# A transformer's attention with queries and keys split in place and turned by DMA

### What is the reference?

```python
q = rms_norm(einsum('btd,ndh->btnh', x, q_kernel), q_norm_scale)     # 16 heads of 128
k = rms_norm(einsum('bsd,kdh->bskh', x, kv_kernel[0]), k_norm_scale) # 8 heads: 2 query heads share one
q, k = apply_rope(q, positions), apply_rope(k, positions)
mask = (j <= i) & (i - j < 128)
logits = where(mask, einsum('btkgh,bskh->bkgts', qg * ATTN_SCALE, k), min)
enc = einsum('bkgts,bskh->btkgh', softmax(logits), v)
out = einsum('btnh,nhd->btd', enc, out_kernel)
# then: MoE of 8 experts (top 2) + shared; second layer: attention of 32 heads of 8, SwiGLU with a Hadamard transform
```

### What was edited?

The transposes of queries and keys on TensorE go, and with them two of the uses of the PSUM bank `misc` in each unit. ScalarE now makes the high half from the rotated values in SBUF, before they are turned, and VectorE the low half; both lie side by side in a new buffer `qkn`, one place per row tile. The sync engine waits for the low half and issues one DMA transpose per row tile, of six 128x128 float16 blocks (192 KB), from `qkn` to `qk`. The scores wait for both of a unit's transfers, the next high half waits for the transfer that reads its place, and VectorE waits for its own low half before it writes new rotary products.

```diff
 for _item in ORDER:
     _uses = []
     if _item[0] == "at0":
-        _uses = [("t1", _item[1] - 1, _t) for _t in range(TT) if 1 <= _item[1] <= 16]
-        _uses += [_m for _m in MID_AT0.get(_item[1], []) if _m[0] in MISC_KINDS]
+        _uses = [_m for _m in MID_AT0.get(_item[1], []) if _m[0] in MISC_KINDS]
     elif _item[0] in MISC_KINDS:
         _uses = [_item]
     for _k in _uses:
         MISC[_k] = len(MISC) + 1
-        if _k[0] in ("t1", "q1", "k1", "v1", "at"):
+        if _k[0] in ("q1", "k1", "v1", "at"):
             _hi += 1
             MISC_HI[_k] = _hi
 NPAIR = B // 2
...
         qml = sb("qml", [P, 4, DC * T], F16)
         ctt = sb("ctt", [17, 2, T], F16)
         small = sb("small", [P, 512], F32)
+        qkn = sb("qkn", [P, TT, 2, 3, HD], F16)
         NARENA = 24 * 256
         arena = sb("arena", [P, NARENA], F32)
         farena = sb("farena", [P, 2048], F32)
...
             return found
 
 
-        ra, rb, qkh, qkl, smx, pth, ptl, ench, encl = carve(arena,
-            [(768, F32), (768, F32), (768, F16), (768, F16), (2 * 768, F32), (384, F16), (384, F16),
+        ra, rb, qk, smx, pth, ptl, ench, encl = carve(arena,
+            [(768, F32), (768, F32), (2 * 768, F16), (2 * 768, F32), (384, F16), (384, F16),
              (256, F16), (256, F16)])
         ra = ra.rearrange("p (t k h) -> p t k h", t=TT, k=3)
         rb = rb.rearrange("p (t k h) -> p t k h", t=TT, k=3)
-        qkh = qkh.rearrange("p (y k n) -> p y k n", y=2, k=3)
-        qkl = qkl.rearrange("p (y k n) -> p y k n", y=2, k=3)
+        qk = qk.rearrange("p (y w k n) -> p y w k n", y=2, w=2, k=3)
+        qkh, qkl = qk[:, :, 0], qk[:, :, 1]
         smx = smx.rearrange("p (y k n) -> p y k n", y=2, k=2)
         pth = pth.rearrange("p (k n) -> p k n", k=6)
         ptl = ptl.rearrange("p (k n) -> p k n", k=6)
...
         rope_sum = signal("rope_sum", 2 * U0)
         qk_rstd = signal("qk_rstd", 2 * U0)
         k_norm = signal("k_norm", 2 * U0)
+        qk_hi_done = signal("qk_hi_done", 2 * U0)
+        qk_lo_done = signal("qk_lo_done", 2 * U0)
+        qk_turned = [signal(f"qk_turned{t}", U0, 16) for t in range(TT)]
         s_mm = signal("s_mm", 2 * U0)
         s_max = signal("s_max", 4 * U0)
         s_shift = signal("s_shift", U0)
...
 
         passed_pool = sem("passed_pool")
         passed_dve = sem("passed_dve")
+        passed_sp = sem("passed_sp")
 
         with nc.Block() as block:
             @block.sync
...
                         sp.dma_start(gate[:, s], gates_dram[2 * i + s, l * 512:(l + 1) * 512]
                                      .rearrange("(k n) -> k n", k=2).partition_broadcast(P)).then_inc(ld_g[s].handle, 16)
 
+                    def turn(e, t):
+
+                        sp.wait_ge(qk_lo_done.handle, qk_lo_done.count(i, 2 * e + t + 1))
+                        sp.sem_inc(passed_sp, 1)
+                        if t == 0:
+                            sp.wait_ge(s_mm.handle, s_mm.count(i, 2 * (e - 1)))
+                            sp.sem_inc(passed_sp, 1)
+                        sp.dma_start_transpose(qk[:, e % 2, :, :, t * P:(t + 1) * P].rearrange("p w k n -> p (w k) n"),
+                                               qkn[:, t].rearrange("p w k n -> p (w k n)"))\
+                          .then_inc(qk_turned[t].handle, 16)
+
                     for s in range(2):
                         load_gates(0, s)
+                    for e in range(11):
+                        for t in range(TT):
+                            turn(e, t)
                     for s in range(2):
+                        if s == 1:
+                            for e in range(11, U0):
+                                for t in range(TT):
+                                    turn(e, t)
 
                         sp.wait_ge(o_read.handle, o_read.count(i, n_o(0, s)))
                         sp.dma_start(xin[:, s], x_in[2 * i + 2 + s].rearrange("(t p) d -> p t d", p=P))\
...
                     if t is None:
                         return hth[:, s, c, :], htl[:, s, c, :]
                     return hth[:, s, c, t * P:(t + 1) * P], htl[:, s, c, t * P:(t + 1) * P]
-
-                def qk_turn(e, t):
-
-                    misc_begin(("t1", e, t))
-                    wait(k_norm, 2 * e + t + 1)
-                    for k in range(3):
-                        last = nc.tensor.transpose(misc[:, k * P:(k + 1) * P], ra[:, t, k, :], ident)
-                    last.then_inc(misc_mm.handle, 1)
 
                 def qkv(e, t):
                     s, g = divmod(e % U0, NKV)
...
 
                 def scores(e):
 
-                    wait(misc_free, MISC[("t1", e, 1)])
+                    for t in range(TT):
+                        wait(qk_turned[t], e + 1)
                     wait(s_max, 4 * e)
                     y = e % 2
                     for k in range(2):
...
                         p_turn(u - 3, 0)
                     if 0 <= u - 2 < U0:
                         scores(u - 2)
-                    if 0 <= u - 1 < U0:
-                        qk_turn(u - 1, 0)
                     if 0 < u < U0:
                         qkv(u, 0)
-                    if 0 <= u - 1 < U0:
-                        qk_turn(u - 1, 1)
                     if 0 <= u - 3 < U0:
                         p_turn(u - 3, 1)
                     if 0 < u < U0:
...
                     nc.scalar.activation(dst, src, ACT.Copy, scale=scale).then_inc(misc_hi.handle, 1)
 
                 def qk_hi(e, t):
-                    copy_hi(qkh[:, e % 2, :, t * P:(t + 1) * P], misc[:, 0:3 * P].rearrange("p (k n) -> p k n", k=3),
-                            ("t1", e, t), 1.0 / WS)
+                    wait(k_norm, 2 * e + t + 1)
+                    wait(qk_turned[t], e)
+                    nc.scalar.activation(qkn[:, t, 0], ra[:, t], ACT.Copy, scale=1.0 / WS)\
+                        .then_inc(qk_hi_done.handle, 1)
 
                 def p_hi(e, b):
                     lo, hi = ((0, 2), (2, 6))[b]
...
                     return n, lambda: nc.vector.tensor_tensor(into, tmp, base, ALU.add)
 
                 def qk_lo(e, t):
-                    c = slice(t * P, (t + 1) * P)
-                    split_lo(qkl[:, e % 2, :, c], misc[:, 0:3 * P].rearrange("p (k n) -> p k n", k=3),
-                             qkh[:, e % 2, :, c], ("t1", e, t), 1.0 / WS)
+                    wait(qk_hi_done, 2 * e + t + 1)
+                    nc.vector.scalar_tensor_tensor(out=qkn[:, t, 1], in0=ra[:, t], scalar=1.0 / WS, in1=qkn[:, t, 0],
+                                                   op0=ALU.mult, op1=ALU.subtract).then_inc(qk_lo_done.handle, 1)
 
                 def p_lo(e, b):
                     lo, hi = ((0, 2), (2, 6))[b]
...
                                                    scalar=1.0 / WS, in1=vh0[:, e % 4, t, :],
                                                    op0=ALU.mult, op1=ALU.subtract)
                     src = bank[t][:, 0:3 * P].rearrange("p (k h) -> p k h", k=3)
+                    wait(qk_lo_done, 2 * (e - 1) + t + 1)
+                    dve.sem_inc(passed_dve, 1)
                     nc.vector.tensor_tensor(ra[:, t], src, ropec[:, t], ALU.mult)
                     hh = HD // 2
                     nc.vector.tensor_tensor(rb[:, t, :, 0:hh], src[:, :, hh:HD], ropes[:, t, :, 0:hh], ALU.mult)
```

### What does the profiler show before the change?

One profiled execution on the slowest core, in us unless ns is written; L12 is line 12 of the kernel. 1 busy time (PEld: TensorE's weight loads), 2 busy tenths in 40 slices (PEclk: granted clock), 3 DMA queues, 4 the chain that ended last, 5 costly groups with the idle time before them and its releaser, 6 DMA issues.

```text
span 3269.3 us, 78370 instructions
## 1 busy us (share of the span) xinstructions
PE 2867.4 (88%) x24744; PEld 2142.8 (66%) x24744; DVE 2571.9 (79%) x8707; ACT 1912.5 (58%) x7033; POOL 830.2 (25%) x1263
## 2 busy tenths in 40 slices
PE   2889988899888998889988899888998899988998
PEld 1556775568655686567766677566775577755777
DVE  7886769868698686986779777797778967689676
ACT  3763747537485384744747456573656736576274
POOL 0432025320252203421044210442014420143202
PEclk6999689997899979998699987999879996799978
DMA  7000000000000000000000000000000000000000
GB/s 258 8 5 8 5 9 8 8 5 5 15 1 8 8 2 15 5 4 8 2 15 5 5 8 2 15 5 8 5 2 15 5 8 5 5 12 5 8 5 8
DMA packets 18689, 43.34 MB, mean 13 GB/s; under 512 B 1683, under 2 KB 11027, under 8 KB 17844
## 3 DMA queue, kind: packets, MB, share of 16 engines
q1 hardware_dynamic: 18230, 37.82, 3.5%
HBM read 33.55 MB, written 4.26 MB: 12 GB/s over the span
## 4 chain that ended last, share of the span: by engine, by line
PE 37%; DVE 29%; issue 18%; ACT 10%; POOL 3%; DVEq 1%; POOLq 0%; ACTq 0%
PE bank L623 10%; PE bank L625 9%; PE bank L624 9%; ACT arena L1011 6%; PE bank L843 5%; DVE arena L1224 3%; DVE arena L1181 3%; DVE arena L1199 2%; DVE arena L1242 2%; POOL farena L1155 2%; DVE arena L1213 2%; DVE arena L1210 2%; DVE arena L1212 2%; DVE vl L1206 2%; PE bank L637 1%
## 5 line engine op out<-in xcount | busy, mean ns | idle before, releaser
L1155 POOL TENSOR_TENSOR farena<-farena 128x256 f16<-128x256 f32 x352 | 237.4, 676 | 1058.8 <-ACT farena L1068 1058.8
L1011 ACT ACTIVATE arena<-arena,small 128x128 f32<-128x128 f32 (+1 forms) x1024 | 450.8, 444 | 75.6 <-DVE small L1309 74.8
L623 PE MATMUL bank<-hth,whi 128*128 128x256 f16 x1536 | 423.8, 276 | 0.0
L624 PE MATMUL bank<-htl,whi 128*128 128x256 f16 x1536 | 422.6, 275 | 0.0
L625 PE MATMUL bank<-hth,wlo 128*128 128x256 f16 x1536 | 422.0, 275 | 0.0
L1059 ACT ACTIVATE farena<-bank 128x256 f32<-128x256 f32 x352 | 134.3, 381 | 476.3 <-PE bank L625 389.4
L1304 DVE CUSTOM_DVE_ANT_0 arena<-bank,con 128x128 f32<-128x128 f32 (+1 forms) x1024 | 307.9, 354 | 49.0 <-PE bank L625 33.0
L843 PE MATMUL bank<-con,arena 128*128 128x128 f32 x1536 | 315.3, 377 | 25.5 <-ACT arena L1011 25.3
L1315 DVE TENSOR_TENSOR arena<-bank,arena 128x512 f16<-128x512 f32 x384 | 250.6, 684 | 99.2 <-ACT arena L1017 98.2
L1017 ACT ACTIVATE arena<-bank 128x512 f16<-128x512 f32 x384 | 222.1, 588 | 176.5 <-PE bank L843 176.0
L623 PE MATMUL bank<-k1h,qmh 32*128 32x128 f16 (+1 forms) x1024 | 284.8, 291 | 35.4 <-DVE small L1304 18.7
(11 more groups left out here) (185 smaller groups left out, 8712.7 us busy)
## 6 DMA issues: line engine op xcount, KB each, us to landing
arena<-in_wall_dram SPq DMA_DIRECT2D x16, 730.0 KB, 6.3
gate<-gates_dram SPq DMA_DIRECT2D x32, 256.0 KB, 3.6
xin<-in_x_dram SPq DMA_DIRECT2D x18, 256.0 KB, 2.7
out_dram<-xs SPq DMA_DIRECT2D x16, 256.0 KB, 2.2
whi<-in_wmod_dram SPq DMA_DIRECT2D x2, 1536.0 KB, 10.0
farena<-in_wall_dram SPq DMA_DIRECT2D x4, 730.0 KB, 6.5
wlo<-in_w2t_dram SPq DMA_DIRECT2D x1, 1024.0 KB, 4.8
con<-in_con_dram SPq DMA_DIRECT2D x1, 456.0 KB, 12.3
```

Source lines behind the costliest of these rows:

```text
L623: nc.tensor.matmul(dst, lhs[0], rhs[0], start=start, stop=False, skip_group_check=skip)
L624: nc.tensor.matmul(dst, lhs[0], rhs[1], start=False, stop=False, skip_group_check=skip)
L1011: nc.scalar.activation(a, a, ACT.Exp, bias=nb1[:, y, 4 * t + j:4 * t + j + 1], accum_out=sum1[:, s, t, 4 * gr + j:4 * gr + j + 1])\
L1155: nc.gpsimd.tensor_tensor(fl[:, z, :], fa[:, z, :], fh[:, z, :], ALU.subtract)\
```

### What were the times without the change?

| what | value |
|---|---|
| measured time, median of 3 runs | 3250.91 us (3247.67 to 3272.6) |
| profiled execution, span | 3269.3 us |
| TensorE busy | 2867.4 us (88%) |
| VectorE busy | 2571.9 us (79%) |
| ScalarE busy | 1912.5 us (58%) |
| GpSimd busy | 830.2 us (25%) |
| transposes of queries and keys on TensorE (L651) | 768, 142.8 us busy; idle before them 166.4 us |
| share of DMA queue q1 | 3.5% |

### What did the forecast say?

The prediction took VectorE to bound the first attention, with a transfer added inside its loop. 120 loops at 1.8 us gave 216 us, plus 24 us for meeting GpSimd: 3251 + 240 = 3490 us, range 3340 to 3760.

### Did it help?

Change in run time: +5.7%.

The changed kernel takes 3438.9 us (median of 4 runs, 3436.4 to 3448.5) against 3249.3 us before: 190 us more, a ratio of 1.057 (95% interval 1.054 to 1.060).

The account below looks back on a forecast made before the run.

Parts of the forecast that it names:

- VectorE was the bound: In the first attention VectorE is busy 18.26 of 18.50 us, so at best a unit stays near 8.2 us.
- a loop of 6.0 us: First attention's loop without the transfer: 8.24 - 0.91 - 0.90 - 0.4 = 6.0 us; transfer time beyond 2.2 us lengthens the unit.
- The landing: From VectorE's low half to the transfer's landing 4.0 us was taken, making the unit 10.0 us, 1.8 us more.
- The meeting of VectorE and GpSimd: VectorE's low half, with both sources in SBUF, may meet GpSimd's sums: 0.2 us a unit, 24 us.
- 15 units a pass: About 15 loops in each of 8 passes of the first attention each lose 1.8 us: 216 us.

### Why was the prediction right, and which of its terms were not?

The main cause is the place of the wait, not the work that was moved. The first attention is a pipeline of 16 units in each of 8 passes, and the change puts a DMA transfer between VectorE's low half of a unit and TensorE's matmuls for its scores: 3.07 us from one to the other (median) where 0.91 us had done. TensorE runs its instructions in order and meets the scores ahead of the projection that feeds ScalarE and VectorE. So it idles some 2 us a unit, its clock falls behind most of these gaps, and VectorE, which had been full in the units of 8.24 us, waits for the projection. With only the projection put ahead of the scores, and all transfers kept, the kernel took 3331 us instead of 3439: 108 of the 190 us came back.

- **That VectorE was the bound and little could be won by taking work from TensorE: right.** Before, VectorE was busy 18.26 of 18.50 us in two units. With the projection ahead of the scores and the low half at its old speed TensorE was busy 71 us less in the stage than before, and the kernel still took 3303 us, 1.4% more than before.
- **That a unit is a loop of 6.0 us plus the time from the low half to the scores: right.** The prediction took 6.0 us for TensorE's scores and projection, ScalarE's squares and VectorE's products, without the transfer. The changed kernel's units at full clock took 9.42 us; without the 3.07 us to the scores and the 0.43 us of the slower low half, 5.9 us are left. With TensorE kept busy in the gap a unit took 9.32 us, and the same sum gives 5.9.
- **The landing was mis-sized.** The prediction took 4.0 us from low half to scores, an estimate above its slowest row of a transfer; it is 3.07, of which 1.21 is the issue. With that alone the loop gives 9.1 us a unit where 10.0 were forecast.
- **The clock was missing from the sum.** After idling 2.0 to 2.7 us for a transfer, TensorE ran part of the scores and the next projection at the lower of its two levels, 1.2 GHz: 0.43 us for 512 columns instead of 0.22. The projection lies in the same loop, so the unit grows with it. Of 32 units with the same gap of 2.0 us, 23 ran at a granted clock of 0.84 or 0.85 and took 10.7 to 11.2 us, and 9 kept 1.00 and took 9.4 us; what decides between them is not shown. Eight matmuls of no use in each gap kept the clock at 1.00 in all 32, took 78 us off the stage and 58 us off the kernel. The Trainium skill's page "TensorE: Matmul & The Clock Gate", section "HAM oscillation — how this bites in real kernels", describes a kernel in which TensorE waits for a DMA in every step of a loop and starts each next step at the lower clock. The trace agrees for most units, and with gaps of 2.0 to 2.7 us, shorter than the waits of 3 to 5 us in that kernel.
- **The meeting of VectorE and GpSimd was mis-sized for a unit, and near in the sum.** The prediction added 0.2 us a unit, 24 us in all. It is 0.43 us (0.98 us against 0.55), 47 us of VectorE's busy time. With the first source in PSUM the changed kernel took 26 us less, and the one with the projection ahead of the scores 28 us less; the other 20 us of busy time were hidden or lost elsewhere. In the 109 low halves that began while GpSimd's addition of the rotary products ran, the end came 0.41 to 0.42 us after that of the addition. In the 20 that began before it, the low half kept its 0.55 us and the addition took 1.24 us instead of 1.00. With one source in PSUM neither was slowed. The Trainium skill's page "SBUF — State Buffer", section "SBUF: two separate sides", says that of a VectorE instruction with two inputs in SBUF and a GpSimd instruction that reads SBUF, the one that starts first shuts the other out for the whole of its length. The trace agrees on who waits; the low half ended somewhat sooner behind the addition than the 0.55 us that it takes alone.
- **Not every unit pays.** The prediction counted 15 units a pass, all of 8.24 us before. Only five were, the sixth to the tenth; the others took 6.6 to 10.7 us. Of the 184 us, these five intervals in eight passes hold 104, and the first three of a pass, where the pipeline fills, 65. The remaining seven, where VectorE also has norms and routing, hold 16: the last four, for example, took 9.41, 10.20, 10.73 and 9.41 us on average after, and 9.46, 10.08, 9.72 and 9.34 before.

So the total, 240 us forecast and 190 measured, came out close in part by luck: terms that were too large (the landing, the number of units that pay) met one that was missing (the clock). With the clock kept up by the matmuls in the gap, the stage was 106 us longer than before, under half of what the forecast had without any fall of the clock.

The parts do not add up, since the clock falls only behind the wait. What remains open: with the projection ahead of the scores and the low half from PSUM, the kernel is still 46 us slower than before. The stage holds 15 us of it; TensorE idles 7.6 us there at a wait that this run adds, which may be a part of them. The rest of the kernel took 17 us more than in the profiled execution before, which was itself longer than the median. Between the stages the passes of that kernel took 261 to 265 us, those of the kernel before 256 to 264, at granted clocks of 0.83 to 0.85 and 0.82 to 0.87. No experiment was made on this, and its cause is not shown.

### What carries over to other kernels?

When work is moved from an engine to a DMA, read first how long the consumer may wait before it delays the next producer on its engine; here it was 2.2 us by the prediction's estimate, and a transfer needed 3.07. Look also at the clock that TensorE is granted behind such a wait. In a software pipeline, put work that does not need the transfer ahead of the instruction that waits for it: that one move was worth more than half of the loss. And count the operands: an instruction that took one source from PSUM and now takes both from SBUF can meet GpSimd; here that made 0.98 us of 0.55.

### What did the runs show of the hardware?

- A DMA transpose of six 128x128 float16 blocks (192 KB) from SBUF to SBUF took 1.21 us to issue and landed 2.8 us after the start of the issue (median); with three blocks 1.18 and 2.3 us. The queue's packets went from 18,230 to 223,030, 800 for each of the 256 transfers, and its share of the DMA engines' time from 3.5 to 11.3%.
- In units that had run at a clock of 1.00 before the change, a gap of 2.0 us on TensorE was followed by several matmuls at 1.2 GHz in 23 of 32 cases. In one such unit, with a gap of 1.99 us, the first six scores still ran at full speed, and the lower clock came 0.5 us after the start of the first.
- Eight matmuls of no use in each of these gaps made the kernel 58 us faster.
- A VectorE instruction of 0.55 us with one source in PSUM took 0.98 us with both in SBUF when it began while a GpSimd addition ran. When it began first, the GpSimd addition took 1.24 us instead of 1.00.
